# The modulation of chunks 1 to 3 moves from GpSimd to VectorE in the projection of an AdaLN block

## The diff under test

VectorE's `second_norm` now begins with four operations: for both batches a multiplication of the chunk's rows by `1 + ca`, then for both an addition of `sa`. GpSimd's twelve operations on chunks 1 to 3 are gone, and its count `base` starts at 0. The arithmetic is the same; `on_two` only repeats a row over the tiles.

```diff
             def second_norm(c, at, nth):
+                for b in range(B):
+                    h = h_tile[c % 2][:, b]
+                    dve.wait_ge(ln1_done, c * B + (b + 1))
+                    v.tensor_tensor(h, h, on_two(mod[:, b, M_CA], TILES), ALU.mult).then_inc(h_ready, 1)
+                for b in range(B):
+                    h = h_tile[c % 2][:, b]
+                    dve.wait_ge(h_ready, (c - 1) * 2 * B + b + 1)
+                    v.tensor_tensor(h, h, on_two(mod[:, b, M_SA], TILES), ALU.add).then_inc(h_ready, 1)
+
                 def h_of(b, t):
                     if t == 0:
-                        if not (isinstance(c, int) and c == 0):
-                            wait_apart(dve, h_ready, c * B + (b + 1 - B))
+                        wait_apart(dve, h_ready, (c - 1) * 2 * B + B + b + 1)
                     return h_tile[c % 2][:, b, t, :]
...
             pool.wait_ge(fixed_done, 1)
-            pool.wait_ge(ca_ready, 1)
-
-            def modulate(c, b, at):
-                h = h_tile[c % 2][:, b]
-                pool.wait_ge(ln1_done, c * B + (b + 1))
-                g.tensor_tensor(h, h, on_two(mod[:, b, M_CA], TILES), ALU.mult).then_inc(pool_step, 1)
-                pool.wait_ge(pool_step, at)
-                g.tensor_tensor(h, h, on_two(mod[:, b, M_SA], TILES), ALU.add).then_inc(h_ready, 1)
-
-            def pair(c):
-                for b in range(B):
-                    modulate(c + 1, b, c * B + (b + 1))
-
-            for c in range(CHUNKS - 1):
-                pair(c)
-
...
-            base = B * (CHUNKS - 1)
+            base = 0
```

## What the kernel has to compute

```python
# x: [2, 2048, 256], 16 heads of 16, 8 experts, top 2; all float32
sa, ca, ga, sb, cb, gb = (silu(c) @ wmod) in six rows of 256 per batch
h = layernorm(x) * (1 + ca) + sa              # first norm, modulation
xn = layernorm(h) * ln_gamma + ln_beta        # second norm
q, k, v = xn @ W_qkv.T + b_qkv
ctx = softmax(q k^T / 4) v                    # per head
x = x + ga * (h + ctx @ W_out.T + b_out)
h = layernorm(x) * (1 + cb) + sb
x = x + gb * experts(h)                       # three layers, top 2 of 8
```

## Where the time went without the edit

| | |
|---|---|
| time, median of 3 | 1864.64 us |
| profiled execution: time, span | 1863.34 us, 1861.5 us |
| busy PE, DVE, ACT, POOL | 92%, 88%, 73%, 25% |
| granted clock of TensorE, mean | 0.949 |
| L1609 and L1611, GpSimd's modulation | 14.1 us each, 6 operations each |
| first scores of the attention | at 148.06 us |

### One profiled run, no edit

The page is one execution under the profiler, slowest core; times in us unless marked ns, Lnnn a source line. Parts: engine busy times, 40 slices in busy tenths (PEclk is TensorE's granted clock), DMA queues, the critical chain, the costliest instruction groups (busy, mean ns, idle before and its releaser), DMA issues.

```text
span 1861.5 us, 36360 instructions
## 1 busy us (share of the span) xinstructions
PE 1703.7 (92%) x14364; PEld 782.1 (42%) x14364; DVE 1628.9 (88%) x2093; ACT 1356.0 (73%) x2490; POOL 464.5 (25%) x544
## 2 busy tenths in 40 slices
PE   6795999999999999999999999999999954399995
PEld 3462333333333333333333333333333443398984
DVE  7878999999999999999999999999997366388883
ACT  4430688888888888888888888888888723256662
POOL 3401132222232222231100000100000047356666
PEclk9895899999999999999999999999999976699997
DMA  4477123342264343226413111400000033689994
GB/s 162 132 184 135 30 79 118 73 125 76 82 127 114 113 75 112 76 82 143 125 41 64 30 30 52 76 26 13 13 13 11 16 115 122 228 252 293 248 273 59
DMA packets 130487, 192.72 MB, mean 104 GB/s; under 512 B 21702, under 2 KB 98060, under 8 KB 125836
## 3 DMA queue, kind: packets, MB, share of 16 engines
q1 hardware_dynamic: 113708, 168.75, 32.5%
q0 software_dynamic: 16608, 21.64, 6.0%
HBM read 91.53 MB, written 93.81 MB: 100 GB/s over the span
## 4 chain that ended last, share of the span: by engine, by line
PE 79%; DVE 8%; ACT 3%; DMA 3%; POOL 2%; issue 2%; SPq 1%; POOLq 0%; DVEq 0%; ACTq 0%
PE ps L791 30%; PE ps L769 24%; PE ps L756 12%; PE ps L901 8%; DVE small L1338 2%; POOL out L1740 2%; PE ps L698 1%; DMA out<-xs,t 1%; ACT t L1076 1%; PE ps L921 1%; ACT t L1056 1%; PE ps L707 1%; POOL sorted_rows L1722 1%; DVE small L1189 1%; DMA q<-q_parts 1%
## 5 line engine op out<-in xcount | busy, mean ns | idle before, releaser
L1338 DVE TENSOR_REDUCE small<-ps 128x2 f32<-128x1024 f32 x1024 | 1247.5, 1225 | 41.2 <-PE ps L756 36.2
L1076 ACT ACTIVATE t<-ps 128x512 f32<-128x512 f32 x1024 | 555.4, 595 | 87.1 <-PE ps L769 70.6
L1076 ACT ACTIVATE prob<-ps 128x512 f32<-128x512 f32 x1024 | 556.4, 597 | 77.1 <-PE ps L769 60.4
L769 PE MATMUL ps<-q,k 50*128 50x512 f32 x2048 | 533.5, 498 | 2.5 <-DMA q<-mrows 2.4
L756 PE MATMUL ps<-k,q 48*128 48x512 f32 x2048 | 440.1, 411 | 22.0 <-DVE small L1338 13.1
L769 PEld LDWEIGHTS ps<-q,k 50*128 50x128 f32 x2048 | 209.3, 183 | 429.3 <-ACT t L1076 197.4
L791 PE MATMUL ps<-t,vall 128*17 128x256 f32 x4096 | 321.7, 386 | 8.5 <-ACT t L1056 8.3
L791 PE MATMUL ps<-prob,vall 128*17 128x256 f32 x4096 | 320.9, 385 | 0.4 <-ACT prob L1076 0.4
L756 PEld LDWEIGHTS ps<-k,q 48*128 48x128 f32 x2048 | 210.9, 191 | 41.6 <-DVE small L1338 31.5
L1644 POOL CAST mparts<-small 128x8 fp32r<-128x8 f32 x64 | 10.5, 193 | 730.6 <-DVE small L1345 730.6
L1740 POOL DMA_INDIRECT out<-xs,t x92 | 149.7, 1627 | 101.2 <-DVE xs L1566 40.3
(11 more groups left out here) (193 smaller groups left out, 1383.2 us busy)
## 6 DMA issues: line engine op xcount, KB each, us to landing
sorted_rows<-pad_row SPq DMA_DIRECT2D x72, 520.0 KB, 6.1
wx<-w_parts SPq DMA_DIRECT2D x23, 1538.0 KB
k<-k_parts SPq DMA_DIRECT2D x48, 256.0 KB, 9.4
q<-q_parts SPq DMA_DIRECT2D x192, 64.0 KB, 2.8
hs<-sorted_rows SPq DMA_DIRECT2D x23, 520.0 KB, 10.1
q_parts<-parts SPq DMA_DIRECT2D x16, 512.0 KB, 5.1
k_parts<-parts SPq DMA_DIRECT2D x16, 512.0 KB, 6.9
raw<-w SPq DMA_DIRECT2D x24, 256.0 KB
```

The source lines that it names most:

```text
L769: mm(bank_of(i, j), k6[h, n // CHUNKS % 2, r, k * P:(k + 1) * P], q6[h, n % 3, r, :], start=True, stop=True).then_inc(st_mm[j], 1)
L1076: nc.scalar.activation(prob[k % 2][:, 2 * r + j, :], bank_of(i, j), ACT.Exp, scale=HD ** -0.5).then_inc(exp_done, 1)
L1338: v.tensor_reduce(mx[n % 2][:, t, r, :, kb], pair_of(i), AX.X, ALU.max).then_inc(max_done, 1)
```

## A guess before measuring

VectorE's queue in front of y bounds chunks 1 and 2: 9.8 - 10.7 = -0.9 us there, then 4.9 for chunk 3 against 1.4 slack, its turn 2.6 us later; attention untouched. Forecast 1867.2 us, between 1862.8 and 1871.5.

## Measured

The edit hardly moved the run time (+0.18%).

The kernel takes 1867.06 us (median of 20 runs, 1863.76 to 1872.05), the kernel before in the same comparison 1864.32 us: a ratio of 1.0018, 95% interval 1.0010 to 1.0027, so 3.4 us (1.9 to 5.0) more. The profiled execution took 1865.77 us, span 1863.9 us.

A forecast was written before the change was run, and what follows sets the result against it.

The forecast's parts named there:

- The stalls are GpSimd's, 10.7 us, and vanish: Second norms, chunks 1 and 2: 28 small VectorE operations held up by GpSimd fall from 15.5 to 4.8 us.
- The forecast's way to slower: Second norms: stalls not GpSimd's stay, chunks 1 and 2 pay 4.9 us each, chunk 3 another 3.5; 1878 us; slower 0.11.
- The modulation costs VectorE 4.9 us a chunk: VectorE's second norm, chunks 1 to 3: twelve added 128x1024 operations at 1222 ns each, 4.9 us a chunk.
- 0.9: VectorE's path up to chunk 2: 9.8 us of added operations less 10.7 of vanished stalls, 0.9 us sooner.
- Chunk 3's turn starts 2.6 us later, and everything behind it moves by as much: TensorE, chunk 3: y done at 117.4 instead of 113.4 us, 1.4 slack; last stores, q loads, first scores move too.
- the term which the forecast did have: VectorE's delay of chunk 3's turn on TensorE: 2.6 us later, from y done at 117.4 us.
- The forecast's own sum: Chunk 3's turn: added VectorE operations of three chunks, less 10.7 us of stalls and 1.4 us of slack; forecast 2.6 us.

## Afterwards

### Why the prediction was right

The forecast was 1867.2 us, 2.6 us more than before; measured were 1867.06 us and a ratio worth 3.4 us (1.9 to 5.0). The main cause is the one forecast: chunk 3's modulation lies on VectorE in front of the y that TensorE waits for, and that chunk had no stalls to give back. With only chunk 3's four operations put back on GpSimd, at a time when VectorE was busy with splits, TensorE turned chunk 3 at 114.65 us instead of 118.22, the first scores began at 148.83 instead of 153.41, and the ratio to the kernel before fell from 1.0018 to 0.9989 (0.9977 to 1.0000). But that wait costs in two ways, its length and a lower TensorE clock behind it, and the forecast had only the first; that its number fits so well is in part luck (3 below). Both kernels were traced twice; the pairs of traces below are these.

1. *The stalls are GpSimd's, 10.7 us, and vanish.* Right to the tenth: four groups of 128x8 operations went from 15.5 to 4.8 us. With GpSimd working at the old times on a tile that nothing else reads, 12.3 us of stalls came back and the ratio was 1.0082; so it is GpSimd's activity and not the shared rows. With the modulation of chunks 1 to 3 left out altogether the time was 0.9956 of that before: the stalls, with the wait of TensorE that they bring, cost 8.2 us of it. The forecast's way to slower, 1878 us with the stalls staying, is ruled out.

   The Trainium skill's page "SBUF — State Buffer" (section "Who interferes with whom") has a lock between VectorE and GpSimd, for VectorE's instructions with two SBUF inputs or in a two-port mode. The traces agree: before the change the 128x8 tensor_tensor operations took up to 2.26 us beside GpSimd, while a reciprocal, with one input, took 0.20 us in the middle of a GpSimd operation. One tensor_scalar, also with one input tensor, was held up too, for 2.30 us; whether it ran in a two-port mode no run here shows.

2. *The modulation costs VectorE 4.9 us a chunk.* Slightly too much: in a row the four operations took 4.54 us (107.27 to 111.81 us in the trace after), since the next starts 0.08 us before the one in front of it has ended. For chunks 1 and 2 that makes a gain of 10.7 - 9.1 = 1.6 us and not 0.9; at chunk 2's turn the two pairs of traces show 1.35 and 2.03.

3. *Chunk 3's turn starts 2.6 us later, and everything behind it moves by as much.* Later it was, 3.4 us in the first pair of traces and 1.1 in the second, but the step failed in a term that was missing: TensorE's clock. After the waits of 3.0 us in chunks 2 and 3 the granted clock was 0.57 of full as a mean, and the eight value matmuls and the turn behind them took 3.18 + 1.48 us instead of 1.89 + 1.06, so that the queries and keys behind each wait came 1.6 us later still. In the first pair this ate up what chunk 2 had gained (its turn came 1.35 us early, its queries and keys 0.25 late), and chunk 3's queries and keys began 5.05 us late. With TensorE kept busy by 16 transposes in each of these waits, the values took 1.89 us again, chunk 3's queries and keys began 3.0 to 3.7 us sooner, and the ratio was 0.9990 (0.9980 to 1.0001).

   The same trace shows that the term which the forecast did have was too large: with the clock held up, chunk 3's turn came at 116.14 us, 1.33 us later than the 114.81 before and not 2.6. The forecast's own sum gives 1.5 with the measured 4.54 us a chunk (13.6 - 10.7 - 1.4). One error hid the other: about 1.2 us too much for VectorE, and nothing for a clock that takes 1.6 us behind each of two waits.

   The kernel before pays such a price too in some executions, which takes part of the clock's loss out of the difference: after its 2.35 us wait in chunk 2 the values took 1.89 us at a clock of 1.00 in one trace, and 3.39 us at 0.53 in the other. How often that happens was not counted, so how the 3.4 us divide is not shown. The first pair of traces alone, 5.35 us apart at the first scores, would have put the change at 0.29%; the second pair, 3.82 us apart, comes nearer to the 0.18% of the runs.

### What to carry to other kernels

Where a small operation takes ten times as long as its twins, see which engine ends its work at that moment: moving that engine's work can pay for itself, and the receiver's new load is to be set against the stalls chunk by chunk, since a chunk without stalls pays the full price. The better place for such work is beside operations of VectorE that GpSimd does not hold up, as chunk 3's modulation beside the splits, which kept their 0.75 and 0.7 us each. A wait of TensorE can cost more than its length, here 1.6 us more behind one of 3.0 us: price the matmuls behind it at the lower clock too, and if a second trace is to be had, look at whether the clock fell in both.

### What was not expected of the hardware

- After an idle time of TensorE of 2.35 us the granted clock stayed at 1.00 in one trace and fell to 0.53 in another of the same kernel; after 3.00 us the matmuls behind were slow in all six waits of that length in four traces, and after 1.25 us in neither of two. The Trainium skill's page "TensorE: Matmul & The Clock Gate" (section "What's actually happening") says that activity releases the throttle. Here, with 1.91 us of the wait filled by transposes of the identity, the granted clock stayed at 1.00.
- The blocking goes both ways: with both engines on 128x1024 multiplications and additions, VectorE's took 1734 and 2291 ns as a mean instead of 1216 and 1218, and GpSimd's 2720 instead of 2354. Even the smallest operation can wait for the whole of GpSimd's: before the change a multiplication of 128x8 tiles, 0.17 us undisturbed, took 2.26 us and ended with a GpSimd operation (60.73 and 60.71 us).
- In eight traces of kernels that do the same work there, the stretch from the first scores to the output projection varied by 9 us from trace to trace (1288.9 to 1298.2), more than the change moves.
